# Transfers of 125-row tiles, issued whole or as 112 and 13 rows, in a two-layer graph network on one core

### Which function is being tuned?

```python
xn = layernorm(x)
x = x + L0_gnn(xn, src, dst, deg, ...) + L0_mix(xn, ...)     # neighbour mean and own product; flow attention and a feed-forward part
x = x + L0_ffn(layernorm(x), ...)                            # one of 16 experts, chosen for the whole graph
xn = layernorm(x)
x = x + L1_gnn(xn, edges, edge_weight, ...) + L1_mix(xn, ...)  # graph convolution; second flow attention
x = x + L1_ffn(layernorm(x), ...)                            # 2 of 8 experts for each node
return x
```

### Which lines change?

Two constants and a helper are new. Each transfer of rows 0 to 124 is replaced by one of rows 0 to 111 and one of rows 112 to 124, on the same queue and the same semaphore, and the counts that are awaited are raised to match.

```diff
+ROW_CUTS = (slice(0, 112), slice(112, NT))
+
+
+def tile_rows(cut, t):
+
+    return slice(t * NT + cut.start, t * NT + cut.stop)
...
-        sp.dma_start(g.x[0:NT], A["x"].rearrange("(t p) d -> p t d", p=NT)).then_inc(g.x_loaded, 16)
+        for cut in ROW_CUTS:
+            sp.dma_start(g.x[cut], A["x"].rearrange("(t p) d -> p t d", p=NT)[cut]).then_inc(g.x_loaded, 16)
...
-                    sp.dma_start(to[t * NT:(t + 1) * NT], side_out[0:NT, 2 * (t % 2) + i, :]).then_inc(s[f"side_stored{t % 2}"], 16)
-            sp.wait_ge(s["side_stored0"], 16 * T)
-            sp.wait_ge(s["side_stored1"], 16 * T)
+                    for cut in ROW_CUTS:
+                        sp.dma_start(to[tile_rows(cut, t)], side_out[cut, 2 * (t % 2) + i, :]).then_inc(s[f"side_stored{t % 2}"], 16)
+            sp.wait_ge(s["side_stored0"], 32 * T)
+            sp.wait_ge(s["side_stored1"], 32 * T)
...
-                    act.wait_ge(s[f"side_stored{u}"], 32 * (t // 2))
+                    act.wait_ge(s[f"side_stored{u}"], 64 * (t // 2))
...
-            sp.dma_start(g.xn[0:NT], g.neighbour.rearrange("(t p) d -> p t d", p=NT)).then_inc(arrived, 16)
+            for cut in ROW_CUTS:
+                sp.dma_start(g.xn[cut], g.neighbour.rearrange("(t p) d -> p t d", p=NT)[cut]).then_inc(arrived, 16)
...
-            sp.dma_start(g.x[0:NT], g.own.rearrange("(t p) d -> p t d", p=NT)).then_inc(s["own_in"], 16)
+            for cut in ROW_CUTS:
+                sp.dma_start(g.x[cut], g.own.rearrange("(t p) d -> p t d", p=NT)[cut]).then_inc(s["own_in"], 16)
...
-                sp.dma_start(A["out"][t * NT:(t + 1) * NT], g.x[0:NT, t, :]).then_inc(s["out_stored"], 16)
-            sp.wait_ge(s["out_stored"], 16 * T)
+                for cut in ROW_CUTS:
+                    sp.dma_start(A["out"][tile_rows(cut, t)], g.x[cut, t, :]).then_inc(s["out_stored"], 16)
+            sp.wait_ge(s["out_stored"], 32 * T)
...
-                act.dma_start(A["out"][t * NT:(t + 1) * NT], g.x[0:NT, t, :]).then_inc(s["out_stored"], 16)
+                for cut in ROW_CUTS:
+                    act.dma_start(A["out"][tile_rows(cut, t)], g.x[cut, t, :]).then_inc(s["out_stored"], 16)
```

More of the change, by code:

```diff
@@ L542, in _ @@
             sp.wait_ge(s["weights"], 16 * 17)
-            sp.wait_ge(g.x_loaded, 16)
+            sp.wait_ge(g.x_loaded, 32)
             sp.wait_ge(s["v_done"], T + 2)
@@ L585, in _ @@
             positions.record(nc, dve, c, g)
-            dve.wait_ge(g.x_loaded, 16)
+            dve.wait_ge(g.x_loaded, 32)
             n1.all_stats(nc, c, g.x)
@@ L776, in late_side @@
                 if part == 0:
-                    act.wait_ge(s[f"side_stored{t % 2}"], 32 * (t // 2))
+                    act.wait_ge(s[f"side_stored{t % 2}"], 64 * (t // 2))
                 act.wait_ge(s["side_done"], 2 * t + part + 1)
@@ L1030, in _ @@
             sp.dma_start(x.gate_b[:], A["L0_ffn_bg"].rearrange("(e a) -> e a", a=1)).then_inc(arrived, 16)
-            sp.wait_ge(arrived, 64)
+            sp.wait_ge(arrived, 80)
         @block.gpsimd
@@ L1459, in _ @@
             degrees_in(0)
-            dve.wait_ge(s["own_in"], 16)
+            dve.wait_ge(s["own_in"], 32)
             def combine(t):
```

### Where does the old version spend its time?

One profiled execution on the slowest core, in us unless ns is written; L12 is line 12 of the kernel. 1 busy time (PEld: TensorE's weight loads), 2 busy tenths in 40 slices (PEclk: granted clock), 3 DMA queues, 4 the chain that ended last, 5 costly groups with the idle time before them and its releaser, 6 DMA issues. The chain is left out here.

```text
span 1942.5 us, 26152 instructions
## 1 busy us (share of the span) xinstructions
PE 1701.7 (88%) x8051; PEld 1109.0 (57%) x8052; DVE 891.8 (46%) x2244; ACT 542.0 (28%) x1504; POOL 747.3 (38%) x866
## 2 busy tenths in 40 slices
PE   4569988898588888898799997899999999999996
PEld 4134433545477777544344455677667767767773
DVE  6942267445699999788466666100000000000001
ACT  0011101122488888411111134122112112212212
POOL 0477777777788888740111101300000000052004
PEclk9999999999799999998799997899999999999998
DMA  7100083010200000102100044647205400420003
GB/s 219 30 2 2 2 312 110 9 29 13 79 1 0 1 0 0 53 3 104 49 1 0 1 173 154 198 178 300 83 16 194 189 19 19 189 75 16 22 23 105
DMA packets 75433, 144.18 MB, mean 74 GB/s; under 512 B 21017, under 2 KB 22633, under 8 KB 71149
## 3 DMA queue, kind: packets, MB, share of 16 engines
q1 hardware_dynamic: 48743, 118.60, 16.8%
q0 software_dynamic: 18976, 10.95, 2.5%
q10 hardware_dynamic: 7656, 13.97, 2.1%
HBM read 107.75 MB, written 35.69 MB: 74 GB/s over the span
## 5 line engine op out<-in xcount | busy, mean ns | idle before, releaser
L329 POOL DMA_INDIRECT sorted_edges<-fa_records,fa_edge_slot x313 | 310.2, 991 | 162.7 <-issue 100.4
L2044 PEld LDWEIGHTS et_ps_h<-ex_turned,arena 128*128 128x128 f32 x3072 | 348.9, 193 | 20.5 <-issue 20.5
L2044 PE MATMUL et_ps_h<-ex_turned,arena 128*128 128x128 f32 x3072 | 349.2, 276 | 9.3 <-issue 9.3
L2054 PE MATMUL et_ps_y<-arena,et_hidden_t 128*128 x768 | 337.5, 592 | 0.0
L1955 DVE TENSOR_SCALAR ex_turned<-et_ps_t,ex_ln_g,ex_ln_b 128x128 f32<-128x128 f32 x96 | 32.8, 403 | 583.5 <-PE et_ps_t L2024 583.5
L2054 PEld LDWEIGHTS et_ps_y<-arena,et_hidden_t 128*128 128x128 f32 x768 | 142.2, 190 | 160.7 <-issue 160.7
L1043 POOL TENSOR_SCALAR ad_row<-iota,ad_edges 128x128 fp32r<-128x128 f32 x295 | 209.7, 722 | 39.7 <-PE ad_ps L1119 29.8
L1096 ACT ACTIVATE ad_row_high<-ad_row,ad_edges 128x128 fp32r<-128x128 f32 x472 | 184.2, 391 | 48.4 <-DVE ad_row L1065 33.1
L1118 PE MATMUL ad_ps<-ad_to,ad_row_high 128*128 128x320 f32 x472 | 153.4, 337 | 49.1 <-ACT ad_row_high L1096 45.9
L1926 POOL DMA_INDIRECT xn_rows<-slot_out,from_slots x10 | 12.1, 1215 | 475.0 <-POOLq L1923 472.2
L1063 DVE TENSOR_SCALAR ad_to<-iota,ad_edges 128x320 fp32r<-128x320 f32 x472 | 167.7, 414 | 9.9 <-DMA ad_edges<-sorted_edges 9.9
(11 more groups left out here) (399 smaller groups left out, 2149.9 us busy)
## 6 DMA issues: line engine op xcount, KB each, us to landing
arena<-L_ffn_W SPq DMA_DIRECT2D x16, 4096.0 KB, 18.4
slot_rows<-fa_zeros SPq DMA_DIRECT2D x1, 7424.0 KB, 28.4
slot_out<-fa_zeros SPq DMA_DIRECT2D x1, 7168.0 KB, 50.5
slot_out<-et_y ACTq DMA_DIRECT2D x24, 256.0 KB, 2.0
et_rows_in<-slot_rows ACTq DMA_DIRECT2D x24, 256.0 KB, 2.7
sorted_edges<-fa_records,fa_edge_slot POOLq DMA_INDIRECT x313, 2.1
arena<-x SPq DMA_DIRECT2D x1, 2500.0 KB
neighbour<-fa_Wv SPq DMA_DIRECT2D x10, 250.0 KB
```

What stands on the lines that cost most here:

```text
L329: nc.gpsimd.indirect_dma_start(g.sorted_edges, bass.IndirectOffsetOnAxis(ap=self.edge_slot[0:rows, e:e + 1], axis=0), self.records[0:rows, ...
L2044: last = pe.matmul(ps_h[:, f % 2, i, :], x.weights[:, at:at + P], turned[:, k, :], start=(k == 0), stop=(k == KD - 1))
L2054: last = pe.matmul(ps_y[:], hidden_t[:, i, :], x.weights[:, bass.ds(buffer * (2 * HALF) + (HALF + i * D), D)], start=(i == 0), stop=(i == ...
```

### How long did it take before?

| what | us |
|---|---|
| median of 3 runs | 1950.9 |
| lowest, highest | 1947.69, 1954.26 |
| span of the profiled execution (its time around the span isn't listed) | 1942.5 |
| busy: PE | 1701.7 (88%) |
| busy: PE weight loads | 1109.0 (57%) |
| busy: DVE | 891.8 (46%) |
| busy: POOL | 747.3 (38%) |
| busy: ACT | 542.0 (28%) |
| DMA, mean over the span | 74 GB/s |

### What was expected?

TensorE's expert products led the last-ending chain, but output stores set the end, with DVE waiting for x at the start. Gains 7.8 + 0 + 0 + 0 + 13.1 = 20.9 us took 1950.9 to 1930.0 us, range 1925 to 1939.

### Did it help?

Faster: a run takes 1.2% less time than it did.

The changed kernel takes 1927.6 us (median of 4 runs, 1925.87 to 1930.42), the kernel before 1950.07 us (median of 4, 1947.69 to 1954.26). The ratio is 0.9881, 95% interval 0.9865 to 0.9897: 1.2% less, 22.5 us between the medians and 23.2 by the ratio. Two later comparisons of the same two kernels gave ratios of 0.9909 (0.9879 to 0.9939) and 0.9894 (0.9872 to 0.9916), which are 17.7 and 20.6 us. From here on, a difference given with a ratio is worked out from the ratio.

A forecast was written before the change was run, and what follows sets the result against it.

The forecast's parts named there:

- The share: All edited transfers: rows are dealt equally to as many engines, up to 16, as divide their count; 125 uses 5, 112 uses 16.
- Rival 3: All cut transfers: both pieces queue on the same engines, so the cut does nothing; result 1951 us, chance 0.06.
- rival 2: Whole kernel: scatters run freer or DVE's wait for the own load is kept as gain; 1924 to 1928 us, chance 0.08.
- x load, 7.8: Kernel start: x lands before DVE needs it, scan then waits for PE's count, base trip shortens; gain 7.8 us.
- Side stores, neighbour, own, 0: Attention block's side stores, later neighbour and own loads: waits shorten or go but nothing ends sooner; gain 0 us.
- Output stores, 13.1: Kernel end: full-width stores keep up with tiles made each 0.86 us, no queue builds; gain 13.1 us.
- first rival: Tail gains, start does not: memory contention, slow base load, or POOL and DVE meeting differently; 1937.8 us, chance 0.15.

### Why was the prediction right?

The forecast was 1930.0 us and a gain of 20.9; measured were 1927.6 and 22.5, then gains of 17.7 and 20.6. That these lie so near is in part luck, as their intervals are 3 to 6 us to either side; the terms, measured one by one, are what bears the prediction out. It took the distance of 5.2 to 11.8 us between span and times as the kernel's own, where it is some 1.8 us and the profiled execution was a quick one. That did no harm, since the gain was taken off the median. The span that it forecast, 1921.6, came out as 1926.0.

**The share.** The inference from 0.33 and the divisors of 125 held: full width with the cut at 112, two engines with 62 rows, seven with 119. Rival 3, that the cut does nothing, is out by the out-only kernel. The measured 1927.6 lies in rival 2's 1924 to 1928 as well, but what it rests on did not happen: the scatters took 2.4 us more, and of the own wait 0.4 us was kept.
The Trainium skill's rule that spoke for it (DMA: Bandwidth & Descriptors, rules for kernel authors: two transfers to disjoint partition halves aren't worth it) does not hold for these tiles, which whole keep the share at 0.33. If it held here, the time would have been 1951, as for rival 3.

**x load, 7.8.** Measured 7.5 us at the first scatter and 7.4 in the time of the kernel with x alone. Both links were as told: the scan waits for PE's count at 34.0, and the base row's trip gave 1.0 us, as much as DVE had waited for it; 1.1 was the most it could give. DVE's old wait of 12.63 us was worth 6.5, since DVE now stands 5.6 us for PE's count instead. x landed before DVE asked for it at 20.16. The 10 to 18 us windows moved 224 to 306 GB/s, below the 348 of the weight loads; fill and weights now run beside it, and that they are the reason isn't shown.

**Side stores, neighbour, own, 0.** The kernel with the middle parts alone took 0.4 to 2.7 us more, which is nothing clear of the noise. ACT's wait at the side stores is 23.1 us instead of 26.5, and the copy behind it starts 13.6 us sooner (292.77). Nothing of that is passed on: the block's last normalise step starts 6.5 us sooner (476.36 for 482.87), no more than the scan. DVE's wait for own is gone: its first combine (L1476) starts 21.6 us behind the own issue instead of 22.9. But the second tile's step with two SBUF inputs (L1481, 840.35) takes 3.26 us and ends at 843.61, 0.56 us behind POOL's last addition at 843.05; before, it was the L1468 that ended at 846.90, 0.55 behind 846.35. It stands for POOL's additions as before, as told, and so of the 1.25 us at the first combine little is kept: 0.4 us, as from the own issue to the end of the tile's pair of steps (L1480 and L1481, before L1468 and L1469) it is 43.1 us instead of 43.5.

**Output stores, 13.1.** Measured 12.3 (18.3 to 6.0 us behind the last add) and 12.1 in the time of the kernel with the output alone. The sum took 350 GB/s, 0.73 us for a tile, under the 0.86 us in which the next is made. The stores ran at 262 to 291, so 0.88 to 0.98 us for a tile. A small queue did build: from 1920 us, when the last add ends, to 1923 another 775 KB are moved, which is three tiles where one was to be left. The 0.8 us by which the term was too large are likely there.

**What the sum did not have.** The profile went on record as if its middle were fixed. The memsets began at 473.8 where 471 was forecast, since the scatters took 412.0 us instead of 409.6; in the other executions they took 407.7 to 410.7, without order by kernel. And the step at which DVE meets the memsets moves the block's end by up to 9 us, in one of eleven profiles, and by 3 to 4 in six. The adjacency stage took 297 to 303 us, also without order by kernel. These spreads are as large as the start's whole term, and this is why one pair of profiles showed 16.5 us for a change of about 20. What makes the scatters' and the adjacency stage's spread is open. One condition of the prediction's first rival, POOL and DVE meeting differently, does happen, but with the start as before as well (2.8 us in the middle-only kernel), and the kernel with x alone kept 7.4 of 7.8 in the median, with 2.9 us to either side. So it took little there, as far as these runs can tell.

### What carries over to other kernels?

Read the DMA share of every transfer that someone waits for. Where it is a clean fraction below one, look at the divisors of its row count: a cut into a multiple of 16 and a small rest gives the full width for one more issue, while a cut at the middle can be worse than none.

Cost a removed wait by what is late next, not by its length: 12.63 us of wait were worth 6.5 here. And where POOL fills or clears large buffers beside DVE's chain, small instructions keep it from holding DVE, for 1.2 us more of POOL's time here; compare more than one profile before reading a difference of a few us in the middle of a long kernel.

### What did the runs show of the hardware?

- A narrow transfer holds up the queue behind it. With x on five engines, the next issue on SP stands 14.20 us; with x on seven, x's own two take 9.56; with x at full width, the next takes 0.35. A full-width queue stands too, but for less: the longest of the weights' issues ahead of the scan then takes 6.04 us (two transfers), and the longest single one 5.30.
- An engine's rate isn't fixed. Reading x it was about 25 GB/s on five engines and 19 on seven; the loads at full width reached 25.5 on sixteen (408 GB/s). Storing, it was 26.5 on two and 25.8 on five, and 18 on sixteen (291 GB/s). What sets it is open.
- DVE's normalise step (0.54 us) ends 0.27 to 0.29 us behind a memset of POOL's that it meets, up to 7.76 us after its start. In three executions it began 2.6 us into the first memset: it got in behind the first in two (2.07 and 2.06 us) and only behind the second in the third (5.51).
- Beside memsets of 0.52 us, it takes 0.57 to 0.72 us.
- The memset behind which DVE gets in is followed by one that takes 0.28 us longer (3.79 against 3.51 us for 128x4096).
